# Residual additions made mean-free by centring products, rounding in single steps, weight rounding spread, and a new order of the instructions

### What is the reference?

```python
x = L0_attn_x
x = x + ln(attn(ln(x)))     # 4 blocks of linear attention and a gelu MLP (FF = 512), two norms each
x = x + ln(ffn(ln(x)))      # own norm, fc1, silu, fc2 with int weights (q - 128) * scale; residual + 0.5 z
x = x + ln(scan(ln(x)))     # gates r, i; a = exp(8 r log_sigmoid(lambda));
                            # h_t = a h_(t-1) + sqrt(max(1 - a*a, 0)) * i * x
x = x + ln(fp4(ln(x)))      # xq = fp4(x); h = silu(xq @ fp4(w_gate).T) * (xq @ fp4(w_up).T);
                            # fp4(h) @ fp4(w_down).T     (inner size 352)

def fp4(x):                 # blocks of 16 along the last dim
    scale = max(max(abs(xb)) / 6, 1e-12)
    return round_to_grid(xb / scale) * scale     # grid 0, .5, 1, 1.5, 2, 3, 4, 6 with sign
```

### What does the change do?

- `turn_a`, `turn_z` and `turn_s` transpose by a product with `cmat` = I - 1/128 in place of the identity, so that what is added to `res` has mean zero for each token; the output weights of the last sublayer were centred already. The mean of `res` then stays that of the input: `nmu1` to `nmu3` and the operations `mean_a`, `mean_d`, `mean_s` go.
- `gain_h` is computed directly from the mean square; `ratio_h` then gives the factor by which `add_z` gets `res - mean` back from the normalized row, now kept in `xT`.
- The square root of the scan's drive becomes `Ln` and `Exp` (0.5 x); tables are loaded where the list says, and `xr`, `xi`, `xv` have four buffers instead of two.
- The last normalization and addition (`norm_o` on ScalarE, `add_o` on GpSimd) become one `add_o` on VectorE.
- The FP4 steps become separate entries of the lists; `scales` uses a `tensor_scalar` where it had a `scalar_tensor_tensor` with a constant tile. In the hidden rounding the factor and offset are one multiply-add (`MAGIC1`, `MAGIC0`).
- `quant_weight(0..19)` and `weight(0..4)` are placed singly in the attention steps 18 to 31.
- `keep_busy` goes, as do the uses of bank 7 for it; the bank tables and the order on every engine are new, from about attention step 18 on. `turn_wri` and the decay's logarithm move from the first attention steps to later ones.
- Functions that would put an operation on another engine are defined too and not called.

```diff
+            cmat = sb("cmat", [P, P])
...
+                pool.tensor_scalar(cmat[:], ident[:], -1.0 / P, None, ALU.add).then_inc(s["late_ready"], 1)
...
+            def turn_centered(dst, src, signal):
+                for c in range(C):
+                    last = pe.matmul(dst[:, c * P:(c + 1) * P], src[:, c * P:(c + 1) * P], cmat[:], start=True, stop=True)
+                last.then_inc(signal, 1)
...
-                turn(bank[B_A[n]], row(xT, n), s["a_turned"])
+                turn_centered(bank[B_A[n]], row(xT, n), s["a_turned"])
...
-                turn(bank[B_Y[n]], zT[n % 2], s["z_turned"])
+                turn_centered(bank[B_Y[n]], zT[n % 2], s["z_turned"])
...
-                turn(bank[B_S[n]], cp[n % 2], s["s_turned"])
+                turn_centered(bank[B_S[n]], cp[n % 2], s["s_turned"])
...
-            def keep_busy(times):
-                for _ in range(times):
-                    pe.matmul(bank[7][:], ident[:], w1f[:], start=True, stop=True)
...
-            def gain_h(n):
-                p = n % 2
-                pool.wait_ge(s["rs_1_ready"], n + 1)
-                step(pool.tensor_tensor(veg[:, p, :], rs_1[:, n, :], rs_1[:, n, :], ALU.mult))
-                step(pool.tensor_tensor(veg[:, p, :], veg[:, p, :], acc1[:, n, :], ALU.mult))
-                step(pool.tensor_scalar(veg[:, p, :], veg[:, p, :], 1.0 / P, EPS, ALU.mult, ALU.add))
-                step(pool.tensor_tensor(rsg[:, n, :], veg[:, p, :], nhalf[:], ALU.pow))
-                step(pool.tensor_tensor(rsg[:, n, :], rsg[:, n, :], rs_1[:, n, :], ALU.mult))
-                pool.tensor_tensor(off1[:, n, :], nmu1[:, n, :], rsg[:, n, :], ALU.mult).then_inc(s["nn_done"], 1)
+            def gain_h(n, summed):
+                pool.wait_ge(s["sq1_done"], n + 1)
+                pool.wait_ge(s["mu0_done"], n + 1)
+                src, scale = mean_sq(n, acc1, mv_1, summed)
+                step(rsqrt(veg[:, n, :], rsg[:, n, :], src, scale * (1.0 + EPS), EPS * EPS))
+                pool.tensor_tensor(off1[:, n, :], nmu0[:, n, :], rsg[:, n, :], ALU.mult).then_inc(s["nn_done"], 1)
+            def ratio_h(n, summed):
+                step(rsqrt(ve_1[:, n, :], rs_1[:, n, :], *mean_sq(n, acc1, mv_1, summed), EPS))
+                step(pool.tensor_tensor(rs_1[:, n, :], rs_1[:, n, :], rsg[:, n, :], ALU.mult))
+                pool.tensor_tensor(rs_1[:, n, :], rs_1[:, n, :], veg[:, n, :], ALU.mult).then_inc(s["ratio_done"], 1)
...
-            def add_o(n):
-                pool.wait_ge(s["o_normed"], n + 1)
-                pool.tensor_tensor(row(res, n), row(res, n), xo[n % 2], ALU.add).then_inc(s["o_added"], 1)
...
-            def norm_o(n):
-                act.wait_ge(s["rso_ready"], n + 1)
-                act.wait_ge(s["nsh_done"], n + 1)
-                affine(xo[n % 2], lambda c: bank[B_O[n]][:, c * P:(c + 1) * P], rso[:, n, :], nsh[:, n, :],
-                       "o_normed")
...
+            def add_o(n):
+                dve.wait_ge(s["rso_ready"], n + 1)
+                scaled_sum(n, row(res, n), bank[B_O[n]], rso, row(res, n), "o_added")
...
-                    act.activation(xr[p], xr[p], ACT.Sqrt, scale=0.25).then_inc(s["root_done"], 1)
...
+                act.activation(xr[n % 4], xr[n % 4], ACT.Ln, bias=least[:], scale=0.25).then_inc(s["ln_done"], 1)
...
+                act.activation(xr[n % 4], xr[n % 4], ACT.Exp, scale=0.5).then_inc(s["root_done"], 1)
...
-                step(dve.scalar_tensor_tensor(out=sc[:, 0:blocks], in0=mx[:, 0:blocks], scalar=1.0 / 6.0,
-                                              in1=tiny[:].broadcast_to([P, blocks]), op0=ALU.mult, op1=ALU.max))
...
+                step(dve.tensor_scalar(sc[:, 0:blocks], mx[:, 0:blocks], 1.0 / 6.0, 1e-12, ALU.mult, ALU.max))
...
-                step(dve.tensor_scalar(qm[p], qm[p], 1.0, 1.5 * 2 ** 22, ALU.max, ALU.mult))
...
+                dve.tensor_scalar(qm[p], qm[p], MAGIC1, MAGIC0, ALU.mult, ALU.add).then_inc(s["hm_done"], 1)
```

More of the change, by code:

```diff
@@ L27 @@
 QSTEPS = 9
+SUM, VAR = True, False
+MAGIC1, MAGIC0 = 0.71875 * 2 ** 22, 1.25 * 2 ** 22
 A_BQ, A_BK, A_BV, A_COLS = 384, 385, 386, 387
@@ L37 @@
 LAST = STEPS - NB
[L38 to L52, removed]
+B_A = (6, 6, 6, 7, 0, 1, 4, 6)
+B_H = (4, 6, 6, 1, 3, 5, 6, 1)
+B_F = ((4, 1, 2, 4), (6, 2, 5, 2), (6, 2, 6, 3), (1, 5, 5, 1), (2, 3, 2, 6), (2, 1, 1, 5), (6, 7, 6, 5), (5, 2, 3, 1))
+B_Z = (4, 5, 2, 1, 4, 5, 6, 3)
+B_Y = (0, 5, 5, 2, 7, 5, 0, 1)
+B_E = (3, 5, 6, 6, 0, 0, 1, 0)
+B_R = (3, 3, 7, 6, 6, 0, 1, 0)
+B_I = (7, 5, 3, 3, 6, 2, 6, 1)
+B_S = (1, 1, 5, 7, 6, 6, 4, 6)
+B_Q = (3, 2, 7, 6, 7, 1, 4, 1)
+B_G = ((3, 6, 3, 6), (2, 6, 2, 1), (7, 0, 4, 7), (1, 7, 7, 1), (7, 4, 1, 6), (1, 6, 1, 6), (4, 6, 4, 7), (1, 2, 1, 0))
+B_U = ((1, 4, 2, 1), (7, 0, 5, 4), (4, 7, 1, 4), (0, 2, 5, 6), (6, 2, 7, 1), (3, 0, 5, 4), (5, 3, 0, 2), (0, 7, 5, 2))
+B_T = ((1, 2, 3), (4, 1, 4), (5, 0, 5), (4, 7, 4), (6, 0, 6), (3, 4, 3), (7, 3, 7), (2, 3, 2))
+B_O = (3, 2, 7, 1, 7, 2, 7, 2)
+B_W = (4, 6, 7)
+B_V = 5
 def sandwich(nc, x, wa, wo, w1, w2, vb, wri, vecs, q1, q2, s1, s2, wgu, wd, out):
@@ L132, in sandwich @@
         zT = xe = [sb(f"xe{p}", [P, S]) for p in range(2)]
-        xh = [sb(f"xh{p}", [P, S]) for p in range(2)]
-        hT = [sb(f"hT{p}", [P, S]) for p in range(2)]
+        xh = hT = [sb(f"hT{p}", [P, S]) for p in range(2)]
         w1h = [sb(f"w1h{p}", [P, FF], F32R) for p in range(2)]
@@ L146, in sandwich @@
         xv = [iT[:, 4 * FF + 2 * A_COLS + p * S:4 * FF + 2 * A_COLS + (p + 1) * S] for p in range(2)]
+        spare = [vT[:, C * INNER + p * S:C * INNER + (p + 1) * S] for p in range(5)] + [rT[:, 7 * S:8 * S]]
+        xr, xi, xv = xr + spare[0:2], xi + spare[2:4], xv + spare[4:6]
         xc, qxx, xq = [n1, n2], [a1, r1], [x1T[0], x1T[1]]
@@ L189, in need, with after @@
             if value > 0:
+                eng.wait_ge(s[name], value)
+        def after(eng, by):
+            for name, value in by.items():
                 eng.wait_ge(s[name], value)
@@ L323, in inv2, with constants, weight @@
                 pool.tensor_tensor(rs2[:, n % 2, :], ve2[:, n % 2, :], nhalf[:], ALU.pow).then_inc(s["rs2_ready"], 1)
[L325 to L336, removed]
+            def constants():
+                pool.wait_ge(s["ident_ready"], 2)
+                pool.tensor_scalar(cmat[:], ident[:], -1.0 / P, None, ALU.add).then_inc(s["late_ready"], 1)
+                pool.memset(least[:], 1e-30).then_inc(s["late_ready"], 1)
+                pool.memset(magic0[:], MAGIC0).then_inc(s["late_ready"], 1)
+            def weight(k):
+                if k == 0:
+                    pool.wait_ge(s["ffn_in"], 64)
+                    ins = pool.tensor_scalar(w1f[:], q1_sb[:], -128.0, None, ALU.add)
+                elif k == 1:
+                    pool.wait_ge(s["w1f_step"], 1)
+                    ins = pool.tensor_tensor(w1f[:], w1f[:], s1_sb[:], ALU.mult)
+                elif k == 2:
+                    ins = pool.tensor_scalar(w2f[:], q2_sb[:], -128.0, None, ALU.add)
+                elif k == 3:
+                    pool.wait_ge(s["w1f_step"], 3)
+                    ins = pool.tensor_tensor(w2f[:], w2f[:], s2_sb[:], ALU.mult)
+                else:
+                    pool.wait_ge(s["vec_in"], 16)
+                    ins = pool.tensor_scalar(b2h[:], vec_sb[:, 7:8], 0.5, None, ALU.mult)
+                ins.then_inc(s["w1f_step"], 1)
             def round1(n):
@@ L363, in slot @@
                 at(sum1, 2 * t - 12)
-            for t in range(-4, 22):
+            for t in range(-4, 16):
                 slot(t)
-            def rsqrt(n, name, v, r, mean_sq, scale, eps):
-                p = n % 2
[L371 to L389, removed]
@@ L436, in tail_x, with rsqrt, mean_sq, inv_a @@
-            def tail_x(n):
-                p = n % 2
-                pool.wait_ge(s["qx_done"], n + 1)
+            def rsqrt(v, r, src, scale, eps):
+                step(pool.tensor_scalar(v, src, scale, eps, ALU.mult, ALU.add))
+                return pool.tensor_tensor(r, v, nhalf[:], ALU.pow)
+            def mean_sq(n, acc, mv, summed):
+                return (acc[:, n, :], 1.0 / P) if summed else (mv[:, n, :, 1], 1.0)
+            def inv_a(n, summed):
+                pool.wait_ge(s["sta_ready"], n + 1)
+                rsqrt(vea[:, n, :], rsa[:, n, :], *mean_sq(n, acca, mva, summed), EPS).then_inc(s["rsa_ready"], 1)
@@ new lines, in inv_o, with lift_x, rescale_x @@
+            def inv_o(n, summed):
+                pool.wait_ge(s["sqo_done"], n + 1)
+                rsqrt(veo[:, n, :], rso[:, n, :], *mean_sq(n, acco, mvo, summed), EPS).then_inc(s["rso_ready"], 1)
+            def lift_x(n, **by):
+                pool.wait_ge(s["qx_done"], n + 1)
+                after(pool, by)
+                pool.tensor_tensor(qxx[n % 2][:], qxx[n % 2][:], qmx[n % 2], ALU.subtract).then_inc(s["xs_done"], 1)
+            def rescale_x(n, **by):
+                p = n % 2
+                pool.wait_ge(s["xs_done"], n + 1)
```

(193 more changed lines are left out.)

642 lines of the change are left out of this document (357 added, 285 removed).

### What does the profiler show before the change?

How to read it: one execution, slowest core, us unless ns; L and a number is a source line. 1 busy time by engine, 2 the same in 40 slices (tenths; PEclk the granted TensorE clock), 3 DMA queues, 4 the chain that set the end, 5 groups by cost and what they waited for, 6 DMA issues and landing times. The chain is left out here.

```text
span 708.1 us, 8557 instructions
## 1 busy us (share of the span) xinstructions
PE 611.5 (86%) x2295; PEld 356.7 (50%) x2295; DVE 538.2 (76%) x1654; ACT 560.6 (79%) x1098; POOL 417.0 (59%) x543
## 2 busy tenths in 40 slices
PE   3669999999799699999999999997989787675874
PEld 2235656664465455556566655543444554453563
DVE  7675778777877967877787956547589999999960
ACT  2969899988689589888999889999997759543443
POOL 6144464756556344574546679746567666686574
PEclk9969999999999899999999999999999979997996
DMA  9000000000000000000000000000000000000002
GB/s 267 36 0 2 1 12 7 0 27 0 1 19 1 1 27 0 0 5 1 0 1 0 1 1 1 1 1 1 1 0 1 0 0 16 0 16 1 28 3 59
DMA packets 13103, 9.63 MB, mean 14 GB/s; under 512 B 960, under 2 KB 11648, under 8 KB 13056
## 3 DMA queue, kind: packets, MB, share of 16 engines
q1 hardware_dynamic: 13056, 9.09, 4.4%
HBM read 6.99 MB, written 2.10 MB: 13 GB/s over the span
## 5 line engine op out<-in xcount | busy, mean ns | idle before, releaser
L842 PE MATMUL bank<-x1h,w1h 128*128 128x512 f32 x128 | 85.0, 664 | 4.1 <-DVE x1l L1257 4.1
L322 POOL TENSOR_SCALAR ve<-mv 128x4 f32<-128x4 f32 x32 | 16.5, 517 | 117.6 <-DVE mv L1244 117.3
L853 PE MATMUL bank<-hS,iT 128*128 128x512 f32 x128 | 66.1, 600 | 0.0
L853 PE MATMUL bank<-rT,iT 128*128 128x512 f32 x128 | 65.4, 593 | 0.0
L1215 DVE BATCH_NORM_STATS2 st<-bank 128x6 f32<-128x128 f32 x128 | 28.4, 284 | 42.0 <-PE bank L786 42.0
L535 ACT ACTIVATE hS<-bank,vb_sb 128x512 f32<-128x512 f32 x64 | 43.8, 686 | 19.8 <-PE bank L844 19.6
L998 PE MATMUL bank<-wguT,xT 128*128 128x352 f32 x128 | 47.4, 505 | 8.2 <-ACT att L731 2.6
L844 PE MATMUL bank<-x1h,w1l 128*128 128x512 f32 x128 | 50.7, 396 | 0.0
L843 PE MATMUL bank<-x1l,w1h 128*128 128x512 f32 x128 | 50.7, 396 | 0.0
L535 ACT ACTIVATE rT<-bank,vb_sb 128x512 f32<-128x512 f32 x64 | 43.6, 683 | 0.1
L786 PEld LDWEIGHTS bank<-ident,rT 128*128 128x128 f32 x192 | 24.7, 146 | 34.9 <-issue 22.3
(11 more groups left out here) (248 smaller groups left out, 1930.6 us busy)
## 6 DMA issues: line engine op xcount, KB each, us to landing
res<-in_x SPq DMA_DIRECT2D x8, 256.0 KB, 4.5
iT<-in_w SPq DMA_DIRECT2D x8, 256.0 KB, 3.1
out_x<-res SPq DMA_DIRECT2D x8, 256.0 KB, 2.3
iT<-in_wa SPq DMA_DIRECT2D x4, 193.5 KB, 3.3
q_sb<-in_q SPq DMA_DIRECT2D x2, 256.0 KB, 4.9
s_sb<-in_s SPq DMA_DIRECT2D x2, 256.0 KB, 5.7
iT<-in_wo SPq DMA_DIRECT2D x4, 64.0 KB, 1.9
wgu_sb<-in_wgu SPq DMA_DIRECT2D x2, 128.0 KB, 5.0
```

The costliest lines, as they stand in the source:

```text
L842: pe.matmul(bank[c % 2][:], hi, x1h[n % 2][:], start=True, stop=False)
L853: mm = pe.matmul(bank[2][:], w2s[n // NB % 2][:, c * P:(c + 1) * P], hq4[c][:], start=(c == 0), stop=(c == K - 1))
```

### What were the times without the change?

| | |
|---|---|
| time, median of 3 | 710.54 us (710.36 to 710.92) |
| the profiled execution | 709.97 us, span 708.1 us |
| granted clock of TensorE, mean | 0.953 |
| busy: TensorE | 611.5 us (86%) |
| busy: ScalarE | 560.6 us (79%) |
| busy: VectorE | 538.2 us (76%) |
| busy: GpSimd | 417.0 us (59%) |

### What was predicted before the run?

Three engines were taken to bound the kernel in turn: TensorE in attention, ScalarE around 500 us, VectorE from 560 to 685. The terms -5 +2 -8 +3 -2 summed to -10, so 701 us, range 683 to 717.

### Faster or slower?

New time over old: 0.9533, so faster.

The changed kernel takes 678.12 us, median of 4 runs (674.92 to 678.82), against 710.73 us for the kernel before beside it: a ratio of 0.9533 (95% interval 0.9502 to 0.9563), 4.7% faster. 701 us, range 683 to 717, were predicted. The profiled execution has a span of 676.5 us, 31.6 less than before.

What follows compares the result with a forecast made beforehand.

Steps and rivals of the forecast that it cites:

- Attention: To about 440 us, TensorE nearly full: spreading weight rounding and scalings returns at most 6.49 us of TensorE idling; 5 taken.
- ScalarE's stretch: Around 500 us, ScalarE full: logarithm and exponential for the root +2 us; shorter chains, four gate batches and new order -8.
- the 8 that were put down for them and the order: Around 500 us: squares and gains wait for shorter chains, four batches may be in the gates; with new order -8 us.
- two table loads fewer: Around 500 us: logarithm and exponential replace each root, one pass more for 8 batches, two table loads fewer: about +2 us.
- VectorE's stretch: 560 to 685 us, VectorE full: one-input scales -4 us, five batches of last additions moved from GpSimd 6.8 us; net +3.
- The 4 us that the forecast took off for the one-input form: VectorE's stretch: eight scale instructions of 1084 ns become one-input ones, saving 4 of their 8.7 us.
- End: Kernel's end: ScalarE's normalization (4 x 468 ns) and GpSimd's 1366 ns give way to 4 x 340 ns of VectorE: -1.9 us.
- The way to slower: Last 209 us: without 66 fillers the clock falls to half, TensorE's remaining work doubles and joins the chain: about 720 us.

### Why was the prediction wrong in size?

The direction was right, the size was a third: 10 us faster was forecast, 32.6 measured. The outcome has two causes. The main one is the new order of the instructions, together with the shorter GpSimd chains: it gives 22 us, and nearly all of them appear between the first and the last silu of the gates, the stretch in which VectorE is full, which fell from 152.1 to 132.2 us. The new arithmetic and the spread rounding in the old order took 703.27 us, the new order with the old arithmetic's costs put back 695.41, both together 678.12. The other is the spreading of the weight rounding, until then two blocks of ten VectorE instructions in the way of attention. It gives 9 to 11 us: alone in the kernel before it gave 700.2 us for 711.07, and putting the blocks back into the changed kernel gave 687.23 for 678.12.

- **Attention, forecast -5, measured -9 to -11.** The mechanism was right, the term was mis-sized. The forecast took TensorE's idle 6.49 us in one window, 200 to 300 us, for the most that could come back, and put it at 5. But only the second block stands in that window. The first stands in the window from 120 to 200 us, where TensorE idled another 6.04 us (busy 73.96 of 80); and the granted clock of 0.97 in the later window meant that matmuls ran slower for a while as well: two of them took 1.92 us right behind the wait, and 1.02 before it. With the spread alone, TensorE was busy 77.12 of 80 and 99.03 of 100 us, at a granted clock of 1.00.

- **ScalarE's stretch, forecast -6 net, measured +0.9.** From attention's last gelu to the first gate silu ScalarE was full before and after (busy 94.92 and 97.63 of 100 us), so shorter waits could give back 5 us at most, not the 8 that were put down for them and the order. The forecast's two table loads fewer are not in the traces as such: over the whole kernel there are 53 for 52, in this stretch three for seven. The short chains were needed, though: with the running means and the long gain chain put back into the new order, ScalarE waited 7 us for GpSimd's gains, the first gate silu came 14 us later (525.6 for 511.3), and the kernel took 695.41 us, 17.3 more. The new order has no room for the long chains; in the old order, taking them away gained nothing as it was tried.

- **VectorE's stretch, forecast +3, measured -19.9.** This step failed. It counted instructions added and removed at their mean times, so the 1084 ns of a scale instruction were taken for its price, and the new order was given no effect here. But a part of these means is waiting behind GpSimd inside the instruction: the division of one 128 x 512 tile took 2901 ns before and 685 after, with nothing changed in it, and the shortest scale instruction took 191 ns before and 181 after. Over the stretch these stalls, each instruction's time over the shortest of its form, fell from 29.0 to 17.7 us. With the two-input scale instruction put back into the new order they were 18.5, so it is where VectorE's and GpSimd's instructions meet that counts, not the form. The 4 us that the forecast took off for the one-input form did come (seven of them took 8.5 us in the stretch before, six 3.9 after), but by luck: in the old order seven of the one-input form took 10.5 us. There the new arithmetic cut the stalls to 21.9 us, yet the stretch lasted 158.5 us for 152.1 and the kernel was 3.8 us slower, with TensorE waiting 18.4 us for the additions that VectorE had been given, and VectorE idle for 16.1 us instead of 6.6. Beside the stalls, in the changed kernel 4.3 us of VectorE's work moved into the 100 us before the stretch, where it had been busy 60.27 us; the room there was on the page before, and the forecast named it and gave it no term.

- **End, forecast -2, measured -0.8** from the last gate silu on: the addition of the last row is shorter, but those of the last four rows now stand on VectorE there.

- **The way to slower, 720 us by a falling clock.** It was real and small. Without the fillers alone the granted clock fell to 0.66 between 620 and 660 us, and the time rose from 711.07 to 714.14 us. TensorE had slack there (12 to 14 of 20 us busy even so). The forecast doubled TensorE's work without asking how much of the time was left to it.

On the stalls, the Trainium skill, page "SBUF — State Buffer", section "Who interferes with whom", states that a VectorE instruction with two SBUF inputs contends with a GpSimd instruction that reads SBUF; the page's section "Summary: rules for kernel authors" adds that the second of them to issue blocks until the first finishes. The trace agrees: the scale instruction on 32 elements that began at 638.06 us ended at 640.72, and GpSimd's product at 640.68. The section "Who interferes with whom" also says that `tensor_scalar` can enter a mode that contends as well. The trace agrees there too: the one-input scale that replaced it still took 648 ns in the mean, and one of them 1.83 us, from 529.73 to 531.56, beside a GpSimd product from 528.35 to 531.52; the one on 128 x 88 elements at 519.80 us, with GpSimd idle, took 0.21 us.

What stays open: the new order came with other PSUM banks, four gate buffers instead of two, the root by logarithm and exponential, and no fillers. Only the fillers were tried by themselves, in the old order (714.14 us without them); an order of one engine could not be tried without those of the others, since they wait for each other. The old arithmetic was put back right behind the instructions that feed it, so an order made for it might lose less than 17.3 us. Likewise the new arithmetic was tried in the old order with the last additions at one set of places, where TensorE waited for them; at better places it might gain there. So how the 22 us divide between the order and the chains is not shown.

### What carries over to other kernels?

Compare the mean of a group with the shortest instruction of the same form before pricing it: in this kernel most of the difference was waiting, and a new order, not a cheaper instruction, removed it. A block of low-priority work in a full pipeline costs what it delays; spread singly, it cost 9 to 11 us less here. Work moved to another engine also moves the release of what it reads: look at who waits for that. Shorter chains and a new order belong together: as tried here, each by itself gave 5 us or nothing beyond the spread, and both gave 22.

### What did the runs show of the hardware that was not expected?

A VectorE instruction on 128 x 32 elements took 2.66 us beside a GpSimd product of 128 x 1408, and 0.19 us at its shortest. Its one-input form took 0.18 us at its shortest, and up to 2.66 us beside GpSimd as well. Without the fillers TensorE's granted clock was 0.66 from 620 to 660 us, and the whole kernel lost only 3 of 711 us, as VectorE was full in that time (18.95 and 19.41 of 20 us).
